# Gated attention and mixture of experts on one core: two sets of chunks in place of three, and a new order

## The diff under test

The sets become two: chunks 0 to 5 and chunks 6 to 8. With the formula of `sure` the blocks started per chunk (`DONE`) go from 1, 16, 16, 30, 9, 16, 16, 30, 15 (149 blocks in 76 steps of one or two) to 1, 16, 16, 16, 16, 30, 9, 16, 22 (142 in 72 steps). The priorities and look-aheads of the scheduler get new values, so the order of instructions on all engines is another.

```diff
-    SETS = [[0, 1, 2, 3], [4, 5, 6, 7], [8]]
+    SETS = [[0, 1, 2, 3, 4, 5], [6, 7, 8]]
...
-        URG = {('sp', 'load'): 1.6, ('sp', 'result'): 3.3, ('sp', 'block'): 0.3, ('sp', 'zero'): 3.9,
-              ('sp', 'back'): 0.5, ('dve', 'ln1a'): 5.8, ('dve', 'scores'): 4.1, ('dve', 'values'): -0.4,
-              ('dve', 'sum'): 2.0, ('dve', 'chain'): 2.3, ('dve', 'eo'): -1.0, ('dve', 'xo'): -0.4,
-              ('dve', 'mix'): -0.6, ('dve', 'tab'): 6.5, ('pool', 'inv1'): 4.9, ('pool', 'inv2'): 2.9,
-              ('pool', 'scatter'): 1.2, ('pool', 'post'): 6.1, ('pool', 'gather'): 3.6, ('act', 'ln1b'): 1.3,
-              ('act', 'exp'): 4.9, ('act', 'chain'): 2.9, ('act', 'again'): 5.4, ('act', 'sil'): 4.8,
-              ('act', 'xrT'): 2.6, ('act', 'yr'): -0.6, ('pe', 'sums'): 2.6, ('pe', 'chain'): 1.6,
-              ('pe', 'turn'): 3.6, ('pe', 'upR'): 4.5, ('pe', 'upS'): 6.4, ('pe', 'down'): 2.8}
-        AHEAD = {'tr': 0.8, 'sil': 0.4, 'eo': 0, 'upR': 3.0, 'inv2': 0.4, 'scatter': 1.5, 'down': 0, 'upS': 0.2,
-                'scores': 0, 'gather': 0, 'block': 0, 'chain': 0.4, 'turn': 0.2, 'post': 3.0, 'back': 0.8, 'exp': 0,
-                'ln1b': 0.4, 'sums': 0, 'inv1': 0.8, 'sum': 0.4}
+        URG = {('sp', 'load'): 1.6, ('sp', 'result'): 6.1, ('sp', 'block'): 0.3, ('sp', 'zero'): 3.9,
+              ('sp', 'back'): -0.8, ('dve', 'ln1a'): 5.8, ('dve', 'scores'): 4.1, ('dve', 'values'): -0.4,
+              ('dve', 'sum'): 0.8, ('dve', 'chain'): 0.4, ('dve', 'eo'): -1.3, ('dve', 'xo'): -0.4,
+              ('dve', 'mix'): 4.2, ('dve', 'tab'): 4.4, ('pool', 'inv1'): 3.5, ('pool', 'inv2'): 0.2,
+              ('pool', 'scatter'): 1.2, ('pool', 'post'): 6.1, ('pool', 'gather'): 3.6, ('act', 'ln1b'): -1.9,
+              ('act', 'exp'): 6.6, ('act', 'chain'): -0.1, ('act', 'again'): 5.4, ('act', 'sil'): 4.8,
+              ('act', 'xrT'): 1.1, ('act', 'yr'): -0.6, ('pe', 'sums'): 2.6, ('pe', 'chain'): 1.6,
+              ('pe', 'turn'): 3.6, ('pe', 'upR'): 5.8, ('pe', 'upS'): 7.4, ('pe', 'down'): 2.8}
+        AHEAD = {'tr': 0.8, 'sil': 0.4, 'eo': 0, 'upR': 3.0, 'inv2': 1.5, 'scatter': 1.5, 'down': 0.2, 'upS': 0.2,
+                'scores': 0, 'gather': 0, 'block': 0, 'chain': 0, 'turn': 0.2, 'post': 3.0, 'back': 0.8, 'exp': 0,
+                'ln1b': 0.2, 'sums': 0.4, 'inv1': 0.8, 'sum': 0.2, 'xrT': 0.8}
```

## The program it belongs to

```python
x = x + tanh(g_xattn[0]) * xattn(layernorm(x), ctx_1024, ctx_1024)
x = x + tanh(g_ffn[0]) * ffn(layernorm(x), router_w, experts_bias, w1, w3, w2, sw1, sw3, sw2)
...
def ffn(xf, ...):                       # D, H, E, K = 128, 256, 8, 2
    shared_out = (silu(xf @ sw1) * (xf @ sw3)) @ sw2
    logits = xf @ router_w.T + experts_bias
    rw, sel = top_k(logits, K)
    cw = (one_hot(sel, E) * softmax(rw)[..., None]).sum(axis=1)
    g = einsum('td,edh->teh', xf, w1)
    u = einsum('td,edh->teh', xf, w3)
    moe_out = einsum('te,teh,ehd->td', cw, silu(g) * u, w2)
    return moe_out + shared_out
```

## Where the time went without the edit

| | before |
|---|---|
| median of 3 runs | 664.32 us (662.29 to 666.5) |
| profiled execution: its time, its span | 659.47 us, 657.3 us |
| VectorE (DVE) busy | 529.2 us (81%) |
| TensorE (PE) busy | 465.0 us (71%) |
| GpSimd (POOL) busy | 362.0 us (55%) |
| ScalarE (ACT) busy | 253.3 us (39%) |
| DMA traffic | 93.30 MB, mean 142 GB/s |
| loads of weights and rows for blocks | 149 of 256 KB, 149 of 65 KB |

### Its profile

One profiled execution on the slowest core, in us unless ns is written; L12 is line 12 of the kernel. 1 busy time (PEld: TensorE's weight loads), 2 busy tenths in 40 slices (PEclk: granted clock), 3 DMA queues, 4 the chain that ended last, 5 costly groups with the idle time before them and its releaser, 6 DMA issues.

```text
span 657.3 us, 11405 instructions
## 1 busy us (share of the span) xinstructions
PE 465.0 (71%) x3058; PEld 394.7 (60%) x3058; DVE 529.2 (81%) x1296; ACT 253.3 (39%) x588; POOL 362.0 (55%) x363
## 2 busy tenths in 40 slices
PE   0046074709895989498979895979598889788671
PEld 0035044605883688267966883669468878677671
DVE  6997998899999999999989999978999965111141
ACT  1213214222744173436542652264417533243321
POOL 3012301460578457846777478767874777545633
PEclk9987595859997999699979997969989999899977
DMA  7310101024713661278606713994286246677793
GB/s 242 103 64 12 41 5 64 30 82 137 224 44 97 182 198 50 69 206 262 186 30 181 225 35 74 236 289 148 63 238 183 74 134 191 196 222 214 212 288 145
DMA packets 67980, 93.30 MB, mean 142 GB/s; under 512 B 11160, under 2 KB 38952, under 8 KB 67920
## 3 DMA queue, kind: packets, MB, share of 16 engines
q1 hardware_dynamic: 57040, 69.88, 35.7%
q0 software_dynamic: 10592, 22.70, 12.2%
q10 hardware_dynamic: 288, 0.00, 0.0%
HBM read 69.30 MB, written 26.71 MB: 146 GB/s over the span
## 4 chain that ended last, share of the span: by engine, by line
DVE 46%; SPq 15%; PE 12%; issue 11%; DMA 7%; POOL 6%; ACT 2%; POOLq 0%; DVEq 0%; ACTq 0%
DVE sc L681 9%; DVE prod L676 8%; DVE pv L708 6%; DVE eo L832 5%; SPq L469 4%; SPq L481 4%; SPq L472 4%; DMA xr<-rows_in 4%; POOL rows_in L598 3%; DVE stats L646 3%; PE ps_g L1023 3%; PE ps_g L1038 2%; PE ps_o L975 2%; PE ps_o L990 2%; DVE pv L716 2%
## 5 line engine op out<-in xcount | busy, mean ns | idle before, releaser
L606 POOL DMA_INDIRECT ybuf<-yr,xr x149 | 166.7, 1119 | 118.9 <-ACT yr L940 76.3
L598 POOL DMA_INDIRECT rows_in<-xn,idx x128 | 137.5, 1074 | 39.5 <-issue 37.8
L1038 PE MATMUL ps_g<-xrT,wq 128*128 128x128 f32 x1192 | 149.3, 280 | 1.1 <-ACT xrT L932 1.1
L1038 PEld LDWEIGHTS ps_g<-xrT,wq 128*128 128x128 f32 x1192 | 144.0, 197 | 1.9 <-ACT xrT L932 1.9
L1066 PE MATMUL ps_y<-w2s,eo 128*128 (+1 forms) x852 | 122.2, 288 | 26.2 <-DVE eo L832 12.3
L1066 PEld LDWEIGHTS ps_y<-w2s,eo 128*128 128x128 f32 x852 | 109.7, 199 | 35.5 <-DVE eo L832 18.3
L832 DVE TENSOR_TENSOR eo<-sil,ps_g 128x512 f32<-128x512 f32 (+1 forms) x108 | 72.1, 673 | 70.6 <-ACT sil L925 70.3
L925 ACT ACTIVATE sil<-ps_g 128x512 f32<-128x512 f32 (+1 forms) x108 | 63.7, 592 | 131.1 <-PE ps_g L1038 72.4
L676 DVE TENSOR_TENSOR prod<-xn,ct 128x512 f32<-128x512 f32 (+21 forms) x144 | 93.3, 651 | 1.1 <-issue 1.1
L975 PE MATMUL ps_o<-pv,ident 128*128 128x256 f32 (+5 forms) x72 | 34.2, 565 | 84.6 <-DVE pv L716 84.5
L681 DVE TENSOR_REDUCE sc<-prod 128x64 f32<-128x512 f32 (+21 forms) x144 | 92.5, 648 | 0.0
(11 more groups left out here) (94 smaller groups left out, 424.8 us busy)
## 6 DMA issues: line engine op xcount, KB each, us to landing
wq<-wall SPq DMA_DIRECT2D x149, 256.0 KB, 3.1
xr<-rows_in SPq DMA_DIRECT2D x149, 65.0 KB, 2.8
xo<-ybuf POOLq DMA_DIRECT2D x10, 512.0 KB, 7.6
xt<-in_x SPq DMA_DIRECT2D x7, 512.0 KB, 4.0
ct<-in_ctx SPq DMA_DIRECT2D x7, 512.0 KB, 5.4
out<-xo SPq DMA_DIRECT2D x7, 512.0 KB, 4.4
ybuf<-yr,xr POOLq DMA_INDIRECT x149
wall<-in_L_ffn_w SPq DMA_DIRECT2D x2, 1024.0 KB, 10.3
```

Source lines behind the costliest of these rows:

```text
L598: pool.indirect_dma_start(rows_in, bass.IndirectOffsetOnAxis(ap=idx[:, c % 2, k, t:t + 1], axis=0), xn2[:, c % XN, k, t], None).then_inc(s ...
L606: pool.indirect_dma_start(ybuf, bass.IndirectOffsetOnAxis(ap=xr_i[:, BLOCK[c, r + a] % XG, D + 1:DW], axis=0), yr[:, i % YR, a], None, bou ...
L1038: last = nc.tensor.matmul(ps_g[n % 2][:, q // HC, q % HC, a * P:(a + 1) * P], wq[:, b % WR, q * P:(q + 1) * P], xrT[:, i % 3, a * P:(a + 1 ...
```

## Timing with the edit

New time over old: 1.0066, so slower.

| | before | after |
|---|---|---|
| median of 38 runs each | 661.38 us | 665.46 us |
| ratio to before | | 1.0066 (95%: 1.0047 to 1.0085) |
| profiled execution: its time, its span | 659.47 us, 657.3 us | 663.03 us, 661.3 us |
| VectorE, TensorE busy | 529.2, 465.0 us | 526.4, 455.0 us |
| DMA traffic | 93.30 MB | 90.45 MB |

What follows compares the result with a forecast made beforehand. VectorE was taken to bound until about 510 us, then the routed experts alone. The terms -14 - 9 + 10 sum to -13 us, from 664.3 to 651 us, range 637 to 664.

Steps and rivals of the forecast that it cites:

- seven blocks fewer: Last stretch, from 534 us: one set closing fewer leaves 38 blocks in place of 45, at about 2.0 us each: 14 us less.
- the jam at the second set's end: From 622 us, result loads, adding and stores released all at once fill the DMA engines; its going saves about 9 us.
- three chunks fetched at the very end: Kernel's end: three chunks fetched, not one, about 6 us more, and 4 us more for stores: 10 us in all.
- What bounds: Whole kernel: VectorE bounds until about 510 us; after that only the routed experts are left, where the change mostly acts.
- The new order on VectorE: VectorE's changed instruction order, taken as worth nothing on balance.
- The prediction's way to slower: Chunk 5's closing with 30 blocks delays adding and scatter on GpSimd; VectorE's flow breaks by some 20 us: 672 us.
- with the first set closed at chunk 5, the adding for chunks 0 to 5 can be done before: Adding for chunks 0 to 5 precedes the end, only chunks 6 and 7 wait for the last block; jam goes, 9 us.

## Afterwards

### Why the prediction was wrong: the adding did not go away, it moved into the stretch that sets the end

The prediction was 651 us, from -14 (seven blocks fewer), -9 (the jam at the second set's end gone) and +10 us (three chunks fetched at the very end). Measured were +4 us: medians 661.38 and 665.46 us, ratio 1.0066. "The last stretch" runs from the first load of rows behind chunk 7's scatter (534.3 us before, 536.1 after); its moments below are of one profiled execution of each kernel.

- **What bounds: right for the first 510 us.** VectorE bounds up to about 510 us, and that part barely moved: the last stretch began at 536.1 us, before at 534.3. The new order on VectorE was taken as worth nothing, and the start moved by 1.8 us. In the combination, that is: the new priorities on the old sets make a kernel of 1.030 times the time of before, whose last stretch begins at 556.2 us. The prediction's way to slower had the adding pushed back, which came true, but priced it as 20 us of broken flow on VectorE, which did not come.
- **Three chunks fetched at the end: right, +7.5 us** from the last scatter of results to the end (17.4 against 9.9 us), forecast +10. In the chain the last fetch took 6.75 us, before 2.86: +3.9 where about 6 were forecast.
- **The jam at the second set's end: right as far as it goes.** From the last load of rows to the last scatter of results took 13.8 us, before 23.7: -9.9, forecast -9. The size hangs on where the line is drawn: with the bytes of the adding taken away the loads run further ahead and the same part takes 18.5 us. What is firm is the whole from first load to last scatter: -5.3 us (107.8 against 113.1) where -23 was forecast.
- **Seven blocks fewer, 14 us: wrong, and with it the sentence "with the first set closed at chunk 5, the adding for chunks 0 to 5 can be done before".** The 38 loads took 94.0 us where 45 had taken 89.4: +4.6 in place of -14. The adding of a set can begin only when the set's last block is posted. That is block 95 of 142 now, where it was 63 of 149, and up to there the blocks come out at an even pace (16 in 62 to 68 us), so it was posted at 538 us where it had been 382, and the first adding DMA was issued at 543.8 us and no longer at 406.3. All twelve adding DMAs and six stores then ran beside the loads of the last blocks, with the DMA engines full (share 1.02 against 0.77) and a load of weights landing in 5.1 us against 3.1. With the new sets and the old priorities the set's last block was posted at 506.1 us and the adding began at 509.8; that stretch took 105.4 us to the last scatter of results, so a start some 34 us sooner was not soon enough.

The main cause is this move of the adding by the new sets. Moving the adding of chunks 0 to 3 late in the kernel before, with its sets, priorities and blocks kept (the planned order on TensorE and ScalarE changed with it), stretched the time from the first load to the last scatter of results from 113.1 to 124.7 us and the kernel to a ratio of 1.0118 (671.42 us). And in a kernel with 142 blocks whose first set closes at chunk 3, so that no adding falls into the stretch, 38 blocks took 88.4 us in that measure: 24.7 us less than before, which is what the prediction had summed up for this part (-23). The change has 107.8 us there, so the adding takes back 19.4 of the 24.7. As a whole the kernel closed at chunk 3 was no gain: its stretch began at 553.5 us, and behind its last scatter came the adding of chunks 4 and 5, 33.0 us to the end, 676.84 us in all. The late start does not explain the pace, as the new priorities with the old sets start as late and take 115.6 us for 45 blocks.

How these 19.4 us divide: cutting each adding DMA to one partition of 128 in the changed kernel leaves 99.5 us (8.3 for the bytes); giving TensorE and ScalarE in addition the order that the scheduler makes when the adding counts as free leaves 94.9 us (4.6, which may be the order that the planned adding forces on them, or the noise: the ratios are 0.9897 and 0.9828, and their intervals overlap). With the bytes in place, changing that order gained nothing (ratio 1.0085 against 1.0066). The last 6.5 us were not taken apart; GpSimd's twelve issues of about 1 us each and the 2.75 MB of stores are still in the stretch there and were not tried by themselves.

Three things stand against too simple a story. The same cut of the bytes in the kernel before gave as much (ratio 0.9832, with four adding DMAs in its last stretch), so without the adding's bytes the changed kernel was not ahead of the one before: 0.9897 to 0.9832, and 0.9828 with TensorE's and ScalarE's order made as if the adding were free. Without the bytes its last stretch was 6.9 us shorter (99.5 against 106.4 us), and its end took that back (17.2 against 9.9 us). Second, the priorities do not bring the loss with these sets: the new sets with the old priorities have a ratio of 1.0165, worse than the change as made; but there the last stretch also begins 11 us late, for a reason that no run took apart. Third, TensorE's granted clock was not held: the slower executions of a kernel had the lower clock (after, 661.9 us at 0.876 and 671.86 us at 0.855), and over the recorded runs its median was 0.873 after and 0.880 before. The two profiled executions both had 0.884 and still differ by 4.0 us, so the clock does not make their difference; its share in the difference of the medians stays open.

The DMA page of the Trainium skill ("DMA: Bandwidth & Descriptors", section "Issuing engines are not separate DMA queues") says that DMAs started by ScalarE, SyncE or GpSimd run on the same 16 engines and interleave whoever started them. The traces agree: with the adding issued by GpSimd, SyncE's loads of weights landed in 5.1 us, in 3.3 us when only the bytes of the adding were cut, and in 3.1 us in the kernel with no adding in the stretch.

### What to carry to other kernels

Where work is set free by the last unit of a group, making groups larger moves that work towards the end, whatever the kernel saves in units: look up when the last unit is done at the kernel's real pace (here at 538 us of 661), not when the loads of its group's last units begin (here at 410 us). And ask what runs there already: DMA engines that are 77% busy had little room for another 3.5 MB of adding. In a kernel whose order is planned in advance, one late transfer in the plan changes the order of engines that never touch it, and that change stays when the transfer is made cheap.

### What the runs showed that was not expected

- Each set of priorities did better than the other with the partition into sets that it came with. Old sets with old priorities 1, both new 1.0066, new sets alone 1.0165, new priorities alone 1.0304.
- With the DMA engines full, a better order on TensorE gained nothing: 107.3 against 107.8 us to the last scatter of results. TensorE waited 17.4 us for rows of blocks from 562 to 622 us in place of 6.6. Once the bytes were gone the same order gave 94.9 against 99.5 us, one execution each.
- Adding DMAs of 4 KB in place of 512 KB still landed in a median of 3.5 us, against 7.7 us for the full ones.
